# The copy of the tokens' high halves in ScalarE's order: behind the eleventh exponential, or behind the last

### What is the reference?

```python
h = tok(x)                                   # batch norm, 3x3 depthwise conv, linear
h = jnp.concatenate([h, txt], axis=1)        # (8, 4224, 64)
h = h + attn(layernorm(h))                   # one head, cosine bias, softmax over 4224 keys
z = layernorm(h)
logits = z @ gate_w + gate_b                 # 16 experts
topk_vals, topk_idx = lax.top_k(logits, 2)
topk_w = softmax(topk_vals)
e = relu(z @ w1[e] + b1[e]) @ w2[e] + b2[e]  # for the two chosen experts of a token
h = h + layernorm(z + sum(topk_w * e)) * gamma + beta
```

### Which lines change?

In ScalarE's step, `token_high(n - 1)` stands behind exponential 16 and the second activation of the third trio; before, it stood behind exponential 10. Nothing else moves.

```diff
@@ -1221,8 +1221,6 @@
                     if u == 2 * TOKENS_AT + 3 and a.route:
                         copy_turned(n - 1)
                         copy_logits(n - 1)
-                    if u == 10 and a.route:
-                        token_high(n - 1)
                     if u == 11 and a.ffn:
                         round_tiles(a.trio + 1)
                         relu(a.trio + 1)
@@ -1234,6 +1232,8 @@
                         round_tiles(a.trio + 2)
                     if u == 16 and a.ffn:
                         relu(a.trio + 2)
+                    if u == 16 and a.route:
+                        token_high(n - 1)
                 if a.nxt:
                     exponential(n + 1, 0)
                     exponential(n + 1, 1)
```

### Where does the old version spend its time?

One profiled execution on the slowest core, in us unless ns is written; L12 is line 12 of the kernel. 1 busy time (PEld: TensorE's weight loads), 2 busy tenths in 40 slices (PEclk: granted clock), 3 DMA queues, 4 the chain that ended last, 5 costly groups with the idle time before them and its releaser, 6 DMA issues. The chain is left out here.

```text
span 5393.5 us, 86721 instructions
## 1 busy us (share of the span) xinstructions
PE 3922.6 (73%) x20271; PEld 2716.0 (50%) x20271; DVE 2734.9 (51%) x7238; ACT 1654.9 (31%) x2688; POOL 1997.1 (37%) x2744
## 2 busy tenths in 40 slices
PE   3219888888878787877778777787878878888651
PEld 2205555565545554555545555555545555555451
DVE  8715555544545455544555545454554545454355
ACT  1013333333333332333323333333323333333200
POOL 1112223222344344443344434444343444443444
PEclk6659999899988888988888888888888888898755
DMA  9560000122112221222212221222212221222262
GB/s 328 163 215 7 12 12 13 49 64 63 48 44 64 62 66 29 63 65 64 54 37 66 64 64 35 57 68 61 62 34 66 64 62 39 62 69 67 67 168 64
DMA packets 495742, 372.21 MB, mean 69 GB/s; under 512 B 190622, under 2 KB 469718, under 8 KB 494806
## 3 DMA queue, kind: packets, MB, share of 16 engines
q1 hardware_dynamic: 440426, 222.27, 15.3%
q10 hardware_dynamic: 21344, 95.95, 5.0%
q0 software_dynamic: 33792, 51.97, 3.7%
HBM read 254.08 MB, written 156.85 MB: 76 GB/s over the span
## 5 line engine op out<-in xcount | busy, mean ns | idle before, releaser
L1661 DVE TENSOR_REDUCE maxima<-tops 128x1 f32<-128x512 f32 x2112 | 1390.0, 686 | 1603.3 <-PE tops L1320 1577.4
L1150 ACT ACTIVATE probs<-scores 128x768 f32<-128x768 f32 (+1 forms) x1496 | 1162.1, 791 | 1460.6 <-PE scores L1361 1440.6
L1359 PE MATMUL scores<-query,keys 100*128 (+1 forms) x2904 | 1063.1, 366 | 188.2 <-ACT probs L1150 187.5
L1372 PE MATMUL turned<-probs,values 128*64 128x384 f32 x5808 | 1174.4, 512 | 0.0
L1320 PE MATMUL tops<-keys,next_q 100*128 100x512 f32 (+1 forms) x2376 | 1032.3, 448 | 90.0 <-DVE maxima L1661 72.9
L1361 PE MATMUL scores<-query,keys 128*128 (+1 forms) x2904 | 1032.9, 356 | 0.0
L1359 PEld LDWEIGHTS scores<-query,keys 100*128 100x128 f32 x2904 | 593.5, 204 | 284.7 <-ACT probs L1150 247.1
L1445 PE MATMUL turned<-halves,w_slot 128*128 128x128 f32 x567 | 171.3, 325 | 669.2 <-ACT halves L1205 669.2
L1320 PEld LDWEIGHTS tops<-keys,next_q 100*128 100x128 f32 x2376 | 478.0, 207 | 356.4 <-DVE maxima L1661 233.7
L1361 PEld LDWEIGHTS scores<-query,keys 128*128 128x128 f32 x2904 | 588.9, 203 | 77.5
L1020 POOL DMA_INDIRECT token_rows<-z_rows,z x528 | 518.1, 981 | 191.4 <-issue 176.5
(11 more groups left out here) (203 smaller groups left out, 4352.6 us busy)
## 6 DMA issues: line engine op xcount, KB each, us to landing
w_slot<-expert_pack SPq DMA_DIRECT2D x567, 128.0 KB, 2.1
token_rows<-zero ACTq DMA_DIRECT2D x1, 38976.0 KB, 117.0
token_rows<-token_rows ACTq DMA_DIRECT2D x7, 5184.0 KB, 66.7
z_slot<-token_rows SPq DMA_DIRECT2D x567, 64.0 KB, 1.8
w_slot<-expert_pack SPq DMA_DIRECT2D x567, 64.0 KB
expert_rows<-y_slot SPq DMA_DIRECT2D x189, 96.0 KB
keys<-expert_pack ACTq DMA_DIRECT2D x81, 192.0 KB, 3.1
kept_tokens<-z SPq DMA_DIRECT2D x88, 102.0 KB, 2.4
```

The costliest lines, as they stand in the source:

```text
L1150: nc.scalar.activation(probs[:, prob_slot(u), 0:k, :], scores[score_slot(u)][:, 0:k, 0:CHUNK], ACT.Exp).then_inc(S["p_done"], 1)
L1359: nc.tensor.matmul(scores[score_slot(u)][:, i, 0:CHUNK], keys1[0:E1, cols], query1[0:E1, at], start=True, stop=False)
L1372: mm = nc.tensor.matmul(acc[i * CH:(i + 1) * CH, 0:CHUNK], values[:, p, t, :], probs[:, prob_slot(u), i, :], start=(u == 0), stop=(t >= TI ...
L1661: ins = nc.vector.tensor_reduce(maxima[:, t, j:j + 1], tops[k % 2][:, :], AX.X, ALU.max)
```

### How fast was the old version?

| | |
|---|---|
| median of 3 runs | 5396.99 us (5396.56 to 5398.93) |
| the profiled execution | 5395.98 us, span 5393.5 us |
| TensorE matmul busy | 3922.6 us (73%) |
| VectorE busy | 2734.9 us (51%) |
| GpSimd busy | 1997.1 us (37%) |
| ScalarE busy | 1654.9 us (31%) |
| mean granted TensorE clock | 0.843 of full speed |

### What was expected?

TensorE was taken to set the pace, standing once per step for ScalarE's copy. Gains of 857 us waits, 122 and some 24 us slow matmuls, about 1,000 us, less 60 us for GpSimd, gave 4450 us, range 4385 to 4580.

### What happened to the run time?

New time over old: 0.812, so faster.

The changed kernel takes 4382.76 us (4381.2 to 4385.1, 4 runs) where the kernel before takes 5397.09 us (5396.56 to 5398.93, 4 runs): ratio 0.812, 95% interval 0.8106 to 0.8135.

What follows compares the result with a forecast made beforehand.

Steps and rivals of the forecast that it cites:

- TensorE paces the steady part and stands for ScalarE's wait: Steady step: ScalarE's copy idles 11.89 us for the scatter, TensorE waits behind it; removing this saves 669.2 + 187.5 = 857 us.
- At its new place the copy comes about 3 us after the last scatter has landed: ScalarE's new copy place: with the step 13 us shorter, about 3 us of margin stay, so hardly any wait.
- The slow matmuls behind the stall: TensorE after the stall: 1.9 us more per step, 122 us over 64 steps, some 24 us for 24 others.
- 60 us given back through GpSimd: GpSimd's subtraction waits for the later copy, moving the output chain 1.7 us; its loop nears TensorE's length; 60 us taken off.
- The strongest other side, a hold of 13 us in each step through next_q: Late copy holds GpSimd's subtraction and the next query by more than the stall; about 5,450 us; chance of slower 0.015.

### Why was the prediction right in its direction and missed its range?

The main cause: one wait of ScalarE for the completion of the scatter, in front of exponential 11 and of the rounding of the halves, held TensorE in 87 of the 88 steps. In the steady step ScalarE waited 11.89 us at the copy and TensorE stood 11.48 us for the halves. Putting back this wait alone at the old place, with the copy left at the new one, took the time from 4382.8 to 5404.2 us. Leaving the copy at the old place and taking away what it waited for (the scatters read a constant buffer instead) gave 4384.5 us. So it was the wait, and neither the copy's 0.35 us nor its place.

- **TensorE paces the steady part and stands for ScalarE's wait.** Right. The predicted 857 us of waits went to 0.3 us before the hidden layer and none before the scores. TensorE's idle time as a whole fell by 828.2 us, less than that mainly because it waits about 33 us more before the matmuls of the maxima. ScalarE's strict order is what passes the wait on: in the kernel before, the copy begins at 2542.40 and the exponential behind it, 12 us overdue, at 2542.66. The Trainium skill calls the queues of ScalarE, VectorE and GpSimd "strict FIFO" (PSUM — Partial Sum Buffer, section Engine vs sequencer instructions); the trace agrees.
- **At its new place the copy comes about 3 us after the last scatter has landed.** Right. The copy comes at 2553.49 without a wait. GpSimd issues the last scatter there at 2547.67; with the copy behind exponential 13 the last scatter was issued at 2560.88 and the waiting copy began at 2563.17, 2.29 us later. By these rows I estimate the landing in the changed kernel near 2549.96, 3.5 us before the copy.
- **The slow matmuls behind the stall.** The mechanism was right, its size was too low: 122 us for 64 steps with the experts' layers and 24 us for the 24 others, 146 us together, were predicted, and TensorE's busy time fell by 185.9 us at equal instruction counts. The 1.9 us of a step were read from one step of the kernel before, which is the cheaper of two kinds: TensorE's busy time in it fell by 1.78 us, and by 2.87 us in the next one, behind a stall of the same length. Over 61 steps with experts' layers it fell by 136.6 us (2.24 us each), over 26 others by 44.2 us, where I had taken 1 us each without a row; 5 us lie outside these steps. One of the 26, from one next_q of ScalarE to the next (580.86 to 626.19), was 45.33 us long with a stall of 6.25 us; it is now 36.87 us, so 8.46 - 6.25 = 2.2 us came on top of the stall. Behind the stall the granted clock was 0.56, close to the lower level (1.2 GHz, which is 0.5), and it was 1.00 (2.4 GHz) in the same work after the change. The Trainium skill (TensorE: Matmul & The Clock Gate, section "Wait — 56ns, not 53.3ns?") has back-to-back matmuls start about twice as far apart at the lower clock. The trace agrees in the ratio: L1445 and L1446 followed each other by 0.22 us behind the stall and by 0.11 us elsewhere.
- **60 us given back through GpSimd.** This is the step that failed, and the largest part of the miss. The terms before it came to 1,003 us, which alone would give 4,394 us; with the charge the forecast was 4,450 us, 67 us above the 4382.8 us measured. Of these, 60 us are the charge and 11 us the slow-clock term (40 us too low) less the waits (29 us too high); rounding takes 4 us off. So the charge put the middle too high, and the slow-clock term, sized too low, carried the time past the low end of 4,385 us. The late copy does push the subtraction in front of the output chain (GpSimd waits 400.4 us for it in the run, 42.3 us before), and the delay, 1.55 us in a margin of 2.08 us ahead of the next query, came out close to the "1.7 us against a slack near 2 us" that the prediction named. It fits in the margin, so it costs nothing. With the copy back at its old place and nothing to wait for, the margin was 2.09 us again and the time 4384.5 us. With the subtraction moved behind the output chain the margin was 1.20 us and the time 4381.9 us. Neither is below 4382.8 us by more than the runs differ: the charge was nothing. The other reason given for it, that GpSimd's loop becomes about as long as TensorE's, was wrong too: in the steady step GpSimd is busy 23.7 of 42.68 us and still waits 2.82 and 3.75 us for VectorE and 4.16 us for the copy. What TensorE lost anew, 23.5 us for next_q in 8 places, goes in the trace with the load of the next waves, which SyncE issues behind the table of tiles once per batch; it was hidden as long as the steps were longer. No run moved that load.
- **The strongest other side, a hold of 13 us in each step through next_q.** It had no ground, as the prediction said: at the steady step's end GpSimd's part of next_q waits 0.85 us behind the output, as before, and ScalarE's part is still released by TensorE.

### What carries over to other kernels?

On an engine that runs in order, an instruction that waits long belongs behind everything that others need soon, even if it takes 0.35 us itself; look for the group with little busy time and much idle time before it (here 31.8 us busy, 926.4 us idle). What such a wait costs is its length less the slack of the next product at that place: 11.89 us in front of the halves cost 11.48 us of stall, and with the copy half-way, behind exponential 13, 2.62 us of wait cost 0.1 us of the steady step, since TensorE takes exponential 15 3.77 us after its end. In a step where the wait there was 5.13 us, TensorE stood 2.04 us, and that run took 4412.6 us where the changed kernel takes 4382.8 us: slack that covers the steady step need not cover the others. Where a sum of stalls is plain in the trace, don't take a round figure off for what might come back unless some row shows it over its slack, and add what the slower clock behind each stall costs, read from more than one step.

### What was not expected of the hardware?

The slow clock behind a stall costs more than it seems: 185.9 us of the 1,014 us, or 2.1 us for each of 88 steps, came from matmuls that run faster in the changed kernel and not from waits. In the steps looked at this extra does not go by the length of the stall. Behind two stalls of 11.48 and 11.47 us, in steps that follow each other and do the same work, TensorE was busy 1.78 us and 2.87 us longer than without a stall, and a stall of 6.25 us in a step without the experts' layers brought 2.2 us. In the step with 1.78 us the next six matmuls of L1453 were fast again (0.78 us from 2549.16); in the other they were still slow (1.31 us from 2605.45).
